# Convolutions of three groups on two halves of TensorE's rows, their operands held twice

## The diff under test

The rows of the operands of groups 1 to 3 are held twice, at partitions 0 and 64, and the convolutions of a unit alternate between rows 0.. and rows 64.., either half writing its own bank of `psC`. The zeroed rows are gone, with the memsets and waits for them. The copy of `ufreq` for these groups writes 6 instead of 4 rows per piece, in two transfers; a load is still four transfers, and brings each row twice.

```diff
-    ufreq_of = [ufreq] + [nc.dram_tensor(f"ufreq{n}", [BINS, 4 * g[2] * PIECE], F16, kind="Internal").ap()
+    ufreq_of = [ufreq] + [nc.dram_tensor(f"ufreq{n}", [BINS, 6 * g[2] * PIECE], F16, kind="Internal").ap()
...
-                    self.rows = 6 * self.pieces if n == 0 else P
+                    self.rows = 6 * self.pieces
+                    self.tiles = 1 if n == 0 else 2
...
+                        if g.n:
+                            for h in range(2):
+                                rows = slice(64 * h, 64 * h + 6 * n)
+                                sp.dma_start(U[rows], bass.AP(ufreq_of[g.n].tensor, i * (g.bins * 6 * n * PIECE), [[PIECE, 6 * n], [6 * n * PIECE, g.bins], [1, PIECE]])).then_inc(u_in[s], 16)
+                                sp.dma_start(Fs[rows], bass.AP(filt_rows[g.n].tensor, i * (g.bins * 6 * n * run), [[run, 6 * n], [6 * n * run, g.bins], [1, run]])).then_inc(u_in[s], 16)
...
-                    for n in range(1, len(GROUPS)):
-                        nc.gpsimd.memset(F[:, n], 0.0).then_inc(f_zero, 1)
-                    slots = area[:, 0:8192].rearrange("p (s h z) -> p s h z", s=2, h=2)
-                    nc.gpsimd.memset(slots[:, :, 1], 0.0).then_inc(u_zero, 1)
-                    pool.wait_ge(u_zero, 1)
-                    nc.gpsimd.memset(slots[96:P, :, 0], 0.0).then_inc(u_zero, 1)
...
-                        if g.n < 2:
-
-                            pool.wait_ge(t_mm, g.item + g.items)
-                            nc.gpsimd.memset(area[:, (8192, 14336)[g.n]:(14336, 16384)[g.n]], 0.0).then_inc(u_zero, 1)
...
-                        for wl in range(g.bins // 4):
-                            w = wg * (g.bins // 4) + wl
+                        for wl in range(per // g.tiles):
                             for b in range(B):
-                                at = (wl * B + b) * n
-                                last = nc.tensor.matmul(psC[:, par, at:at + n], U[:, w, par, b], Fs[:, w, :, 1 - par:3 - par],
-                                                        start=True, stop=True, skip_group_check=True)
+                                for h in range(g.tiles):
+                                    rows = slice(64 * h, 64 * h + g.rows)
+                                    U = area16[rows, s * g.slot:s * g.slot + g.bins * PIECE].rearrange("p (w q b c) -> p w q b c", q=2, b=B, c=P)
+                                    Fs = F[rows, g.n, s].rearrange("p (w f v z) -> p w f v z", w=g.bins, f=g.segs, v=3)
+                                    of = h * (per // g.tiles) + wl
+                                    w, at = wg * per + of, (of * B + b) * n
+                                    last = nc.tensor.matmul(psC[:, par, at:at + n], U[:, w, par, b], Fs[:, w, :, 1 - par:3 - par],
+                                                            start=True, stop=True, skip_group_check=True)
```

More of the change, by code:

```diff
@@ L1513, in program @@
             stored = [sem(f"stored{n}") for n in range(4)]
-            f_zero = sem("f_zero")
             u_taken = [sem(f"u_taken{n}") for n in range(1, len(GROUPS))]
-            u_zero = sem("u_zero")
             UNITS = 8
@@ L1560, in load @@
                             sp.wait_ge(c_mm, UNITS * (g.chunk + i - 1))
-                        if first and g.n == 1:
-                            sp.wait_ge(u_zero, 2)
                         if first and g.n:
-                            sp.wait_ge(f_zero, g.n)
-                            sp.wait_ge(u_taken[g.n - 1], 16 * COPIES[g.n])
+                            sp.wait_ge(u_taken[g.n - 1], 32 * COPIES[g.n])
                         U = area16[:, s * g.slot:s * g.slot + g.bins * PIECE].rearrange("p (w z) -> p w z", z=PIECE)
@@ L1570, in load @@
                         n = g.pieces
[L1571 to L1577, removed]
+                        if g.n:
[3 more added lines that the diff above has]
+                                sp.dma_start(Fs[rows], bass.AP(filt_rows[g.n].tensor, i * (g.bins * 6 * n * run), [[run, 6 * n], [6 * n * run, g.bins], [1, run]])).then_inc(u_in[s], 16)
+                        else:
+                            u_bin = 4 * n * PIECE
+                            at = i * (g.bins * u_bin)
+                            sp.dma_start(U[0:4 * n], bass.AP(ufreq.tensor, at, [[PIECE, 4 * n], [u_bin, g.bins], [1, PIECE]])).then_inc(u_in[s], 16)
+                            sp.dma_start(Fs[0:6 * n], bass.AP(filt_rows[0].tensor, i * (g.bins * 6 * n * run), [[run, 6 * n], [6 * n * run, g.bins], [1, run]])).then_inc(u_in[s], 16)
+                            for ri in range(2):
+                                sp.dma_start(U[(4 + ri) * n:(5 + ri) * n], bass.AP(ufreq.tensor, at + 2 * ri * n * PIECE, [[PIECE, n], [u_bin, g.bins], [1, PIECE]])).then_inc(u_in[s], 16)
                     def load_x(t, g):
@@ L1601, in _ @@
                         if g.n == 1:
-                            sp.wait_ge(u_zero, 4)
+                            sp.wait_ge(t_mm, g.item + g.items)
                             load(groups[2], 1, 1)
@@ L1627, in _ @@
                         width = groups[n].pieces * PIECE
-                        rows = 4 * BINS // COPIES[n]
+                        bins = BINS // COPIES[n]
                         for part in range(COPIES[n]):
+                            src, dst = part * bins * U_BIN + U_HL - width, part * bins * 6 * width
                             pool.wait_ge(c_mm, UNITS * turn)
                             turn += 1
-                            pool.dma_start(bass.AP(ufreq_of[n].tensor, part * rows * width, [[width, rows], [1, width]]),
-                                           bass.AP(ufreq.tensor, part * rows * U_HL + U_HL - width, [[U_HL, rows], [1, width]])).then_inc(u_taken[n - 1], 16)
+                            pool.dma_start(bass.AP(ufreq_of[n].tensor, dst, [[6 * width, bins], [width, 4], [1, width]]),
+                                           bass.AP(ufreq.tensor, src, [[U_BIN, bins], [U_HL, 4], [1, width]])).then_inc(u_taken[n - 1], 16)
+                            pool.dma_start(bass.AP(ufreq_of[n].tensor, dst + 4 * width, [[6 * width, bins], [width, 2], [1, width]]),
+                                           bass.AP(ufreq.tensor, src, [[U_BIN, bins], [U_RI, 2], [1, width]])).then_inc(u_taken[n - 1], 16)
                     for g in groups:
@@ L1658, in conv @@
                             pe.wait_ge(u_in[s], g.loads + (j + 1) * g.per_load)
-                            if g.n:
-                                pe.wait_ge(f_zero, 3)
-                                pe.wait_ge(u_zero, 2 * g.n if g.n < 3 else 4)
                         pe.wait_ge(y_lo, 8 * c + u + 1)
-                        U = area16[0:g.rows, s * g.slot:s * g.slot + g.bins * PIECE].rearrange("p (w q b c) -> p w q b c", q=2, b=B, c=P)
-                        Fs = F[0:g.rows, g.n, s].rearrange("p (w f v z) -> p w f v z", w=g.bins, f=g.segs, v=3)
                         n = 2 * g.segs * 2 * NK
-                        for wl in range(g.bins // 4):
-                            w = wg * (g.bins // 4) + wl
+                        per = g.bins // 4
+                        for wl in range(per // g.tiles):
                             for b in range(B):
-                                at = (wl * B + b) * n
-                                last = nc.tensor.matmul(psC[:, par, at:at + n], U[:, w, par, b], Fs[:, w, :, 1 - par:3 - par],
-                                                        start=True, stop=True, skip_group_check=True)
+                                for h in range(g.tiles):
[6 more added lines that the diff above has]
+                                                            start=True, stop=True, skip_group_check=True)
                         last.then_inc(c_mm, 1)
```

## The computation

```python
Vf = jnp.fft.rfft(phi, n=n, axis=0)
Uf_p = jnp.fft.rfft(u, n=n, axis=1)
Uf_m = jnp.fft.rfft(u * sgn3, n=n, axis=1)
U_plus = jnp.fft.irfft(Vf[None, :, :, None] * Uf_p[:, :, None, :], n=n, axis=1)[:, :sl]
U_minus = jnp.fft.irfft(Vf[None, :, :, None] * Uf_m[:, :, None, :], n=n, axis=1)[:, :sl]
...
out = jnp.einsum('btkd,k,kde->bte', U_plus, s, Mpp)
out = out + jnp.einsum('btkd,k,kde->bte', U_minus, s, Mpm)
```

## Baseline

| | |
|---|---|
| time, median of 3 runs | 2764.14 us (2763.86 to 2764.71) |
| profiled execution's own time; its span | 2767.05 us; 2765.3 us |
| TensorE busy | 2443.3 us (88%) |
| VectorE, ScalarE busy | 1717.9 us (62%), 1452.6 us (53%) |
| chain that ended last | TensorE 53%, with `psZ` (L1690) 37% and `psC` (L1670) 13% |
| one eviction of 1024 columns: ScalarE, VectorE | 1.115 us, 1.283 us |
| convolutions' matmuls waiting for GpSimd's zeroing (L1645), in all | 3.4 us |
| convolutions' matmuls waiting for loads of `area`, in all | 53.2 us (6 times) |

### Its profile

How to read it: one execution, slowest core, us unless ns; L and a number is a source line. 1 busy time by engine, 2 the same in 40 slices (tenths; PEclk the granted TensorE clock), 3 DMA queues, 4 the chain that set the end, 5 groups by cost and what they waited for, 6 DMA issues and landing times.

```text
span 2765.3 us, 79196 instructions
## 1 busy us (share of the span) xinstructions
PE 2443.3 (88%) x34045; PEld 1948.4 (70%) x34045; DVE 1717.9 (62%) x2320; ACT 1452.6 (53%) x1834; POOL 485.9 (18%) x468
## 2 busy tenths in 40 slices
PE   2198989957997698689999999999899998999998
PEld 1177777745665444368888888888788887787887
DVE  4655555585887634457666766673666763664663
ACT  1033333365776404456666666663566663664663
POOL 2433544402331019610000000001100001000000
PEclk9599999998999999989999999999999999999999
DMA  5011111109000129854554454445333335454211
GB/s 191 27 43 41 49 34 50 42 3 265 14 3 2 47 107 325 311 115 103 116 115 105 105 116 114 102 87 152 69 68 66 61 62 114 56 59 87 30 28 37
DMA packets 173466, 243.46 MB, mean 88 GB/s; under 512 B 46309, under 2 KB 110151, under 8 KB 170503
## 3 DMA queue, kind: packets, MB, share of 16 engines
q1 hardware_dynamic: 160807, 184.70, 29.6%
q0 software_dynamic: 12448, 55.58, 6.3%
HBM read 176.21 MB, written 105.07 MB: 102 GB/s over the span
## 4 chain that ended last, share of the span: by engine, by line
PE 53%; DMA 3%; DVE 1%; ACT 1%; issue 0%; SPq 0%; POOL 0%; DVEq 0%; POOLq 0%
PE psZ L1690 37%; PE psC L1670 13%; PE psZ L1714 3%; DMA area<-ufreq 2%; DVE Y L1811 1%; PE psT L1703 1%; DMA xo<-spill 1%; ACT Y L1767 1%; SPq L1577 0%; SPq L1575 0%; SPq L1574 0%; POOL area L1645 0%; POOL out_x L1641 0%; ACT zT L1784 0%; ACT area L1776 0%
## 5 line engine op out<-in xcount | busy, mean ns | idle before, releaser
L1811 DVE SCALAR_TENSOR_TENSOR Y<-psC,scales,Y 128x1024 f16<-128x1024 f32 x768 | 976.7, 1283 | 458.4 <-ACT Y L1767 458.3
L1690 PE MATMUL psZ<-Y,M 128*128 128x256 f16 x9216 | 1169.8, 275 | 0.0
L1767 ACT ACTIVATE Y<-psC,scales 128x1024 f16<-128x1024 f32 (+2 forms) x864 | 879.5, 1020 | 513.0 <-PE psC L1670 482.3
L1690 PEld LDWEIGHTS psZ<-Y,M 128*128 128x128 f16 x9216 | 867.9, 96 | 148.9
L1670 PE MATMUL psC<-F,area 128*128 128x64 f16 (+2 forms) x6144 | 482.2, 223 | 56.2 <-DMA area<-ufreq 26.6
L1670 PEld LDWEIGHTS psC<-F,area 128*128 128x128 f16 (+1 forms) x6144 | 363.7, 99 | 123.4 <-DVE Y L1811 51.9
L670 ACT ACTIVATE win<-psX 100x1024 f32<-100x1024 f32 x128 | 131.0, 1023 | 216.5 <-PE psX L610 216.5
L781 DVE COPY wide<-psW 100x1024 f32<-100x1024 f32 x128 | 152.2, 1219 | 38.5 <-PE psW L598 36.8
L610 PE MATMUL psX<-weights,strip 128*100 128x128 f32 x1024 | 142.6, 284 | 24.3 <-issue 13.5
L610 PEld LDWEIGHTS psX<-weights,strip 128*100 128x100 f32 x1024 | 114.7, 134 | 37.4 <-issue 22.9
L1632 POOL DMA_DIRECT2D ufreq<-ufreq x42 | 21.0, 499 | 604.4 <-PE psC L1670 604.4
(11 more groups left out here) (222 smaller groups left out, 2404.7 us busy)
## 6 DMA issues: line engine op xcount, KB each, us to landing
area<-ufreq SPq DMA_DIRECT2D x84, 512.0 KB
ufreq<-shared SPq DMA_DIRECT2D x48, 512.0 KB, 5.6
area<-ufreq SPq DMA_DIRECT2D x168, 128.0 KB
ufreq<-ufreq POOLq DMA_DIRECT2D x42, 512.0 KB, 4.2
filt_rows<-filt SPq DMA_DIRECT2D x12, 1152.0 KB
F<-filt_rows SPq DMA_DIRECT2D x48, 288.0 KB
X<-in_x SPq DMA_DIRECT2D x4, 2048.0 KB, 16.5
mats<-mt SPq DMA_DIRECT2D x16, 512.0 KB, 3.3
```

The lines of the kernel that those rows point to most:

```text
L1690: last = nc.tensor.matmul(psZ[:, s, 0:COLS], M[:, mh, kq], bass.AP(Y, first, [[8 * YP, P], [across, 2], [XS, 2], [2, XS // 2]]), start=(kq ...
L1767: nc.scalar.activation(dst, src, ACT.Copy, scale=scales[:, 0:1]).then_inc(y_hi, 1)
L1811: nc.vector.scalar_tensor_tensor(out=low, in0=src, scalar=scales[:, 0:1], in1=high, op0=ALU.mult, op1=ALU.subtract).then_inc(y_lo, 1)
```

## Forecast, written ahead of the run

TensorE was taken to bound the stage. Shape changes less the saving, 360 x (0.35 - 0.24) = 40 us, less 5 for zeroing, plus 5 for loads, gave 2764 + 40 = 2804 us, range 2712 to 2856 us.

## Timing with the edit

Change in run time: -0.3%.

| | before | after |
|---|---|---|
| time, median of 12 runs each on one chip | 2764.59 us (2761.18 to 2771.83) | 2757.89 us (2746.69 to 2763.11) |
| ratio, 95% interval | | 0.997 (0.9959 to 0.9981) |
| profiled execution's own time; its span | 2767.05; 2765.3 us | 2758.61; 2756.9 us |

A forecast was written before the change was run, and what follows sets the result against it.

The forecast's parts named there:

- The prediction's saving: Convolutions of groups 1 to 3: side-by-side halves shrink 0.46 and 0.49 us to about 0.23, at most 360 x 0.24 = 86 us.
- the price of a change of shape: TensorE, every unit with mixdown: two tile-shape changes, 128 rows to half and back, put at 0.35 us a unit.
- The other side's 0.06 us a change: Strongest opposing case: early weight loads hide changes, about 0.06 us each; 43 and 5 us off, 2716 us; faster: chance 0.34.
- The units without mixdown: Groups 1 to 3: 24 of 384 units, taken off the count, leaving 360 for the saving and the shape changes.
- The zeroing: Groups 1 to 3: the zeroing that is gone was to save some 5 us.
- The doubled loads: Loads double from DMA shares of 0.34 and 0.49; group 2 comes near the DMA's limit, 5 us allowed.

## Review

### Why the time moved as it did

**The main cause of the small gain.** The change halves the convolutions' time on TensorE and pays nearly all of it back in changes of matmul shape. A unit is 1024 columns of convolutions, then twelve mixdown matmuls. Every unit with a mixdown now goes from 128-row matmuls to half-row ones and back. In group 1 a unit took 0.44 us of convolutions and 1.36 us of mixdown before, and takes 0.33 and 1.46 us after: 1.80 and 1.79 us. With the new shapes but all convolutions on one half of the rows, the kernel took 2838.51 us and the parts were 0.56 and 1.46 us, so two changes cost 0.22 us and the side-by-side run saves 0.22 to 0.23 us. Measured by itself, with a further pair of changes (to 32 rows and back) in each of 384 mixdown parts against the same matmuls on 96 rows, a pair cost 68.9 us in all, 0.18 us each. With half the convolutions left out and no change of shape, the kernel took 2703.91 us, 64 us less than the kernel before; the change got 6.7 us.

**The prediction's saving was right.** It read 0.46 and 0.49 us a unit for the convolutions of groups 1 and 2 from the counts of matmuls and expected about 0.23 us with both halves side by side, so 0.24 us saved; 0.22 to 0.23 us was found.

**The term that failed is the price of a change of shape.** It was put at 0.35 us a unit, and so above the saving. No run shows 0.35 us; it was the author's estimate, and the runs show 0.18 to 0.22 us, just under the saving. Its ground were weight loads that idled, in an earlier stage that alternates two shapes, 31.5 us and 22.9 us over 128 changes in either direction, 0.25 and 0.18 us a change. The second figure was misread: the matmuls that follow the small tiles there are mostly those of another line, whose weight loads idled 5.6 us in all (L598), and the 22.9 us are 34 waits, one of them 6.7 us long. Above all, the idle time of weight loads is not TensorE's loss. In the changed kernel the weight loads idle 0.22 us at the change to half rows and 0.10 us at the change back, but part of it lies under matmuls: the 0.10 us, from 2155.72 to 2155.82 us, fall within the convolutions' modelled time, 2155.49 to 2155.89 us. By the starts of matmuls only 0.08 to 0.12 us a change are lost. That a change makes TensorE wait was right, as these figures show, and the size was not; as the ends of matmuls are modelled, the traces do not show what the weight loads wait for. The other side's 0.06 us a change was an assumption too, below all that was found. Over 360 units the difference is 360 x (0.35 - 0.21) = 50 us, about the distance between the 2804 us forecast and the 2757.89 us measured: it turned a forecast of 40 us slower into a small gain.

**The units without mixdown were left out.** The prediction took 24 units off its count, as if nothing could come from a group's first chunk. But those alternate with nothing, so they pay no change of shape, and they run in the loop convolution, ScalarE's eviction, VectorE's eviction, where the shorter convolution counts in full: in group 2 two units went from 3.56 to 3.14 us, 0.21 us a unit. From a group's first convolutions to its first mixdown, groups 1 and 3 gained 1.75 and 1.99 us; group 2 gained 3.40 us, with the wait for a load that had stood behind the zeroing gone too. These 7.1 us in the trace are the larger part of what the kernel gained; groups 2 and 3 gave another 4.9 us in their other units.

**The zeroing.** Some 5 us were expected from the removal of GpSimd's zeroing of unused rows. Its wait of 3.37 us in the transition from group 1 to group 2 did go, but TensorE now waits 3.58 us for VectorE earlier in the same transition, which grew by 1.70 us. In extra_same, the changed kernel with two more matmuls on 96 rows in each mixdown part, that other wait did not come up. There the transition took 26.7 us from its first transposes to the next convolutions, against 31.6 us in the kernel before and 33.3 us in the changed one. Of the 4.9 us between the first two, 1.23 us are a shorter wait of that kind in the kernel before, so about 3.7 us were the zeroing's. The size was near, but the other wait took it back.

**The doubled loads.** 5 us were allowed for them, in group 2, which was taken to come near the DMA's limit. Its DMA share rose only from 0.49 to 0.61, and group 1's from 0.34 to 0.88. With the loads of the loops cut to single ones, group 1 took 4.1 us less, and groups 2 and 3 no less. That the size came out near is luck, as the place was wrong.

### What to carry to other kernels

Running two small matmuls side by side on halves of the array pays, in this kernel, by the number of columns between two changes of shape and not by the number of matmuls: 1024 columns took 0.33 us as eight matmuls (group 1) and 0.34 us as sixteen (group 2), saved 0.22 to 0.23 us, and two changes cost about as much. Price a change by the starts of matmuls on either side of it, since the idle time of weight loads overstates it (0.32 us a unit here, against 0.21 us), and see first at which matmuls that idle time lies. Look for the stretches where the small shape runs alone, as they keep the whole gain.

### What was not expected of the hardware

A short wait in a transition cost about twice its length. In the transition to group 2, TensorE's timeline of the changed kernel:

```profile
2320.70 2.90 PE L1710 MATMUL psZ<-inv,zT 128*128 128x256 f32 x6 [3.58 <-DVE xo L1825]
2323.39 0.85 PE L1699 MATMUL psT<-weights,area 128*128 128x128 f32 x3
2324.03 2.61 PE L1710 MATMUL psZ<-inv,zT 128*128 128x256 f32 x6
...
2326.80 1.46 PE L1710 MATMUL psZ<-inv,zT 128*128 128x256 f32 x6
```

and its windows there (PEclk is the third number from the end):

```profile
2320.00:2328.00 8.00, 7.30 (x24) 6.03 (x25) 1.61 (x4) 0.98 (x2) 1.12 (x2) 0.60 0.27 87
```

After 3.58 us of idle time six matmuls took 2.90 and 2.61 us instead of 1.46, at a mean granted clock of 0.60 in these 8 us. In the kernel before, where the same wait was 1.23 us, the clock stayed at 1.00 and the matmuls at 1.46 to 1.53 us. In extra_same TensorE did not wait there at all, its clock stayed at 1.00, and the transition, shown here by its start and by what follows it, was 6.6 us shorter than in the changed kernel:

```profile
2318.26 0.87 PE L1704 MATMUL psT<-weights,area 128*128 128x128 f32 x6 [0.72 <-ACT area L1777]
...
2344.92 0.64 PE L1666 MATMUL psC<-F,area 24*128 24x64 f16 x32
```

So the wait and the slow matmuls together took back more than the missing zeroing had given in this transition. Behind the wait stands VectorE's own for the load of `xo`: 19.60 us in the changed kernel, 17.16 us before and 16.00 us in the run without the wait. The load of `xo` is issued behind the next group's first load, which the change doubles, but that is so in the run without the wait too; why it came later was not tested.
